# Moving TensorE's wait for the last sparse rows behind tile 0's layers in a recommendation kernel

## The diff under test

TensorE first sums the user vector of tile 1, finishes ffn1 of tile 0, starts tile 1 with its user block and runs tile 0's second layer; then comes the wait for the last sparse rows. Blocks 2 and 3 of tile 1 are now the last of its first layer. Of tile 1's two sparse blocks, ScalarE scales block 2 and VectorE block 3, where VectorE scaled both. VectorE's activations go tile by tile. One transposed block moves to another PSUM bank.

```diff
-        sparse_out = [(spare[:, 0:P], spare[0:E, P:2 * P]), (turned[:, P:2 * P], turned[0:E, 2 * P:3 * P])]
+        sparse_out = [(spare[:, 0:P], spare[0:E, P:2 * P]), (turned[:, P:2 * P], mid[0:E, 0:P])]
...
+        sparse_scaled = sem("sparse_scaled")
...   TensorE
                 nc.tensor.matmul(user_t[1], late_rows[:, j, :], inv_diagonal[:, 1, :], start=(j == 0), stop=False)
-                if j == 0:
-                    turn_sparse(1)
             pe.wait_ge(part_ready, 4)
             nc.tensor.matmul(user_t[1], rescaled_sum[:, :], inv_diagonal[:, 1, :], start=False, stop=True).then_inc(user_done, 1)
             pe.wait_ge(sparse_copied, 2)
             ffn1(0, 3, stop=True).then_inc(ffn1_done, 1)
-            for c in (2, 3):
-                pe.wait_ge(sparse_copied, c + 1)
-                ffn1(1, c)
             pe.wait_ge(user_copied, 2)
-            ffn1(1, 0, stop=True).then_inc(ffn1_done, 1)
+            ffn1(1, 0)
             pe.wait_ge(low_weights_ready, 1)
-            for t in range(TILES):
-                second_layer_of(t)
-            for t in range(TILES):
-                score_of(t)
+            second_layer_of(0)
+            turn_sparse(1)
+            score_of(0)
+            pe.wait_ge(sparse_scaled, 1)
+            ffn1(1, 2)
+            pe.wait_ge(sparse_copied, 3)
+            ffn1(1, 3, stop=True).then_inc(ffn1_done, 1)
+            second_layer_of(1)
+            score_of(1)
...   ScalarE
             copy_user(1)
+
+            act.wait_ge(sparse_turned, 2)
+            normalised(x[2][:, P:2 * P], 2, sparse_out[1][0], 0, P).then_inc(sparse_scaled, 1)
             act.preload_act_table(ACT.Sigmoid)
...   VectorE
-            for c in (2, 3):
-                sparse_features(1, c)
-            for t in range(TILES):
-                activation1(t)
-            for t in range(TILES):
-                activation2(t)
+            activation1(0)
+            activation2(0)
+            sparse_features(1, 3)
+            activation1(1)
+            activation2(1)
```

## The program it belongs to

```python
seq_embed  = concat([emb_seq[i][seq_inputs[:, :, i]] for i in range(2)])      # B x 40 x 128
item_embed = concat([emb_seq[i][item_inputs[:, i]] for i in range(2)])        # B x 128
other_info = concat([dense_inputs] + [emb_sparse[i][sparse_inputs[:, i]] for i in range(3)])
info = concat([q, seq_embed, q - seq_embed, q * seq_embed])                   # q = item_embed, broadcast
h = sigmoid(info @ att_W1 + att_b1)
h = sigmoid(h @ att_W2 + att_b2)
att = softmax(where(seq_inputs[:, :, 0] != 0, (h @ att_Wf + att_bf)[..., 0], NEG_INF))
user_info = einsum('bl,bld->bd', att, seq_embed)
x = batch_norm(concat([user_info, item_embed, other_info]))                   # 128 + 128 + 8 + 192 features
x = prelu(x @ ffn_W1 + ffn_b1, ffn_a1)                                        # -> 80
x = prelu(x @ ffn_W2 + ffn_b2, ffn_a2)                                        # -> 40
return sigmoid(x @ out_W + out_b)
```

## Baseline

| | us |
|---|---|
| median of three executions | 280.01 |
| the profiled execution, its own time | 279.64 |
| its span (slowest core, core 0) | 277.9 |
| GpSimd busy | 236.1 (85%) |
| TensorE busy | 143.2 (52%) |
| spans of the eight cores | 276.4 to 277.9 |

### Profiler output for the unedited kernel

One profiled execution on the slowest core, in us unless ns is written; L12 is line 12 of the kernel. 1 busy time (PEld: TensorE's weight loads), 2 busy tenths in 40 slices (PEclk: granted clock), 3 DMA queues, 4 the chain that ended last, 5 costly groups with the idle time before them and its releaser, 6 DMA issues.

```text
span 277.9 us, 1491 instructions; the slowest of 8 cores (276.4 to 277.9 us)
## 1 busy us (share of the span) xinstructions
PE 143.2 (52%) x413; PEld 62.6 (23%) x415; DVE 60.3 (22%) x182; ACT 47.6 (17%) x90; POOL 236.1 (85%) x344
## 2 busy tenths in 40 slices
PE   1114562646364562636455463637456273849657
PEld 1001221221212121211312122121222132224345
DVE  4000101101010110101010113355060135401453
ACT  1000101112010101111011105112110120212323
POOL 4898898989898989898989898898989898989850
PEclk9999997557575556565575555655555777777797
DMA  3211101111111111011111111111110111011120
GB/s 90 20 24 20 24 19 24 19 23 19 24 21 23 20 22 20 21 21 21 24 19 24 19 24 19 24 21 24 20 24 19 23 19 25 19 22 23 20 17 1
DMA packets 5761, 6.28 MB, mean 23 GB/s; under 512 B 2764, under 2 KB 2904, under 8 KB 5752
## 3 DMA queue, kind: packets, MB, share of 16 engines
q0 software_dynamic: 5440, 5.58, 11.7%
q1 hardware_dynamic: 312, 0.60, 0.8%
HBM read 6.17 MB, written 0.00 MB: 22 GB/s over the span
## 4 chain that ended last, share of the span: by engine, by line
POOL 84%; issue 10%; DMA 2%; PE 2%; POOLq 0%; DVE 0%; ACT 0%
POOL hist L267 55%; POOL idle L266 26%; POOL items L267 1%; POOL sparse_rows L267 1%; DMA sparse_rows<-sparse_table,idx 1%; DMA raw<-index 1%; PE ffn L325 0%; POOLq L81 0%; PE late_bank L410 0%; PE pre L336 0%; PE early_bank L325 0%; PE late_bank L414 0%; PE turned L329 0%; PE early_bank L343 0%; ACT score L513 0%
## 5 line engine op out<-in xcount | busy, mean ns | idle before, releaser
L267 POOL DMA_INDIRECT hist<-table,idx x160 | 152.5, 953 | 26.4 <-issue 26.4
L266 POOL MEMSET idle<- 128x384 uint8 x170 | 74.0, 435 | 3.4 <-DVE idx L530 3.3
L289 PE MATMUL turned<-packed,hist 128*128 128x128 f32 x80 | 22.0, 427 | 70.6 <-DMA hist<-table,idx 70.6
L572 DVE TENSOR_TENSOR prod_t<-turned,item_t 128x512 f32<-128x512 f32 (+1 forms) x21 | 14.0, 667 | 143.2 <-ACT hist_t L436 143.2
L295 PE MATMUL pre<-hist_t,w_hist 128*80 128x512 f32 (+1 forms) x42 | 39.4, 1040 | 10.9 <-ACT hist_t L436 10.9
L297 PE MATMUL pre<-prod_t,packed 128*80 128x512 f32 (+1 forms) x42 | 35.9, 955 | 0.0
L302 PE MATMUL mid<-hidden,packed 80*64 80x256 f32 (+1 forms) x84 | 17.3, 500 | 26.2 <-ACT hidden L439 26.2
L289 PEld LDWEIGHTS turned<-packed,hist 128*128 128x128 f32 x80 | 14.1, 213 | 73.7 <-DMA hist<-table,idx 73.7
L436 ACT COPY hist_t<-turned 128x512 f32<-128x512 f32 (+1 forms) x21 | 11.9, 565 | 103.1 <-PE turned L289 103.1
L439 ACT ACTIVATE hidden<-pre,half_b 80x512 f32<-80x512 f32 (+1 forms) x21 | 13.9, 663 | 83.5 <-DVE pre L578 83.5
L578 DVE TENSOR_TENSOR pre<-pre,item_part 80x512 f32<-80x512 f32 (+1 forms) x21 | 14.1, 670 | 57.7 <-PE pre L297 57.7
(11 more groups left out here) (121 smaller groups left out, 55.7 us busy)
## 6 DMA issues: line engine op xcount, KB each, us to landing
hist<-table,idx POOLq DMA_INDIRECT x160, 2.5
packed<-weights SPq DMA_DIRECT2D x1, 448.0 KB, 4.3
raw<-index SPq DMA_DIRECT2D x1, 127.5 KB, 2.4
sparse_rows<-sparse_table,idx POOLq DMA_INDIRECT x6, 3.4
items<-table,idx POOLq DMA_INDIRECT x4, 3.3
y<-dense_t SPq DMA_DIRECT2D x2, 1.0 KB
dense_raw<-dense_t SPq DMA_DIRECT2D x1, 8.0 KB
x<-dense_t SPq DMA_DIRECT2D x1, 1.0 KB
```

Of the source, the lines that this page charges most:

```text
L266: nc.gpsimd.memset(idle[:, next(turn_of), :], 0)
L267: gp.indirect_dma_start(rows, None, source, bass.IndirectOffsetOnAxis(ap=column, axis=0)).then_inc(landed, 16)
L289: last = nc.tensor.transpose(turned[:, j * P:(j + 1) * P], hist[:, t, (first + j) * D:(first + j + 1) * D], ident)
L572: return nc.vector.tensor_tensor(to[:, 0:size * P].rearrange("p (l b) -> p l b", b=P), source[:, 0:size * P].rearrange("p (l b) -> p l b", ...
```

## On the chip

New time over old: 0.9964, so close to no change.

The changed kernel takes 279.16 us, median of six executions (278.91 to 279.52). The kernel before took 280.15 us in the six beside and before them (279.96 to 280.54). The ratio is 0.9964, 95% interval 0.9951 to 0.9977, so the change saves 1.0 us, with an interval of 0.6 to 1.4. The profiled execution took 279.1 us, its span is 277.3.

A forecast was written before the change was run, and what follows sets the result against it. Core 0's store, bound by TensorE's program order, comes 2.0 us earlier, but GpSimd's final DRAIN to 276.85 plus 0.2 lets 0.85 through; 0.75 us was taken off, giving 279.25 us, range 278.8 to 279.9.

The forecast's parts named there:

- The work moved: TensorE's wait for tile 1's sparse rows, core 0: about 2 us of work moves into idle time; store at about 274.4, 2.0 us earlier.
- the other side: Tile 0's second layer delays the transposes about 1 us at 1.2 GHz; store past 276.9, time about 280.6 us; slower 0.03.
- What bounds the end: Program end, core 0: GpSimd's final DRAIN lasts to 276.85, rest at about 277.05, so 0.85 us arrives instead of 2.0.
- The size: Whole kernel: 0.85 us on core 0, taken as 0.75 us off, to 279.25 us; faster by over 0.2% at 0.66.
- the cut: From 0.85 us on core 0 to 0.75 us, since in timed executions the slowest core need not have the late store.
- The clock: Tile 1's store: 2.0 us earlier on core 0, about 0.7 earlier on cores whose clock already stays at 2.4 GHz.
- The 0.7 us for the cores at 2.4 GHz: Tile 1's store on cores whose clock already stays at 2.4 GHz: about 0.7 us earlier.
- a tail at 1.2 GHz: TensorE falling to 1.2 GHz in the tail: the forecast still holds, since the store has some 1.2 us of room.

## Afterwards

### Why the prediction was right

**The work moved.** The prediction held that the user vector and tile 0's layers fit into TensorE's wait and that the store on core 0 would come at about 274.4 us, 2.0 us earlier. It came at 274.41, 1.94 us earlier; VectorE's step on tile 1 was put at 272.1 and came at 272.13. That is core 0; on four other cores tile 0's layers did not fit into the wait, as told below under the other side.

**What bounds the end.** It held that less than half of the 2.0 us arrives, since GpSimd's final DRAIN ends at 276.85 on core 0 and the program 0.2 us later. The main cause of the measured 1.0 us is this: on the cores where the store of the scores came late, it moves from behind the end of GpSimd's DRAIN to ahead of it, and only the part up to that end counts. The floor is shown: with all of tile 1's work behind its last sparse rows left out the stores came 1.7 to 3.1 us earlier still, and the time stayed at 278.99 us against 279.16; with the last three gathers left out as well it fell to 276.75 us, although TensorE's work was the same. The changed kernel is GpSimd's 170 gathers plus a DRAIN that ends 9.0 us after the last of them.

By the Trainium skill, page "Perfetto Trace Analysis", section "Sequencer-only Instruction (DRAIN, etc)", the profiler's start for such an instruction lies after its wait for semaphores. By that the DRAIN's 18.35 us, of which 9.0 lie behind the last gather, are no wait for another engine's signal; the runs agree so far as it kept its length, 18.32 to 18.40 us in the profiled executions of all kernels with 170 gathers, wherever TensorE's work stood.

**The size.** It took 0.85 us from core 0 and cut it to 0.75 with the argument that the slowest core of another execution need not be one with a late store; measured 1.0 (0.6 to 1.4). Both lie in the interval, and the cut had no row behind it. Other executions point the other way: in 25 of the kernel before, the span of the slowest core has a median of 278.4 us (277.0 to 279.3), half a us above the 277.9 of the profiled one; in the six of the changed kernel it is 277.35 (277.1 to 277.7), and the difference is 1.05. Core 0 itself went from 277.9 to 277.3 and not to 277.05, because its DRAIN began 0.2 us later in this execution. That 0.75 came near 1.0 is therefore partly luck: one execution was taken for all, and it was one of the shorter ones, 279.64 us against a median of 280.01.

**The clock.** The prediction put the gain of the store at 2.0 us where TensorE ran at 1.2 GHz behind the wait and at 0.7 where it ran at 2.4 GHz. It told the 2.0 as work moved into idle time and didn't say that most of it is the clock, which is the step that it had in part wrong. In the kernel before, cores 0, 3, 5 and 6 stood idle for 2.15 to 2.35 us, then the granted clock fell to 0.50, 1.2 GHz, and the store came 5.9 us after the transposes instead of 4.4. With six bf16 matmuls put into that idle time and no work moved, the clock stayed at 1.00, the store came after 4.4 us, and the kernel took 279.03 us, as little as with the change. The Trainium skill, page "TensorE: Matmul & The Clock Gate", section "What's actually happening", has the clock fall when TensorE is idle and knows just these two levels. The windows behind the wait show 0.50 and 1.00 and the transitions between them, but core 5 of the changed kernel fell to 0.50 by 271.9 us with no idle gap between matmuls over 0.4 us in the two microseconds ahead, and there the trace does not agree. So the change has two effects on core 0's store, some 1.5 us by the clock (5.9 against 4.4 us from transposes to store) and some 0.4 by the shorter work at 2.4 GHz (4.4 against 3.97). The DRAIN lets only about the first 0.9 of them through, so the 0.4 can't be seen once the clock stays up. That the clock alone is enough is shown; how much the shorter work would give at 1.2 GHz wasn't tried.

The 0.7 us for the cores at 2.4 GHz was too much: 0.4 us from transposes to store, and not even that where the transposes start late. From the last gather's end to the store, cores 1, 2 and 7 took 6.8 us in the kernel before and 7.0 to 7.4 in the changed one; core 4, the other core at 2.4 GHz behind the wait, went from 7.1 to 6.5. The DRAIN hides this too.

**The other side.** The prediction's route to a slower kernel was tile 0's second layer holding up the transposes by about 1 us on a core at 1.2 GHz, with the store past 276.9 us. Its first step happened. On cores 2, 6 and 7 of the changed kernel, at 1.2 GHz until between 267.7 and 268.7 us, the transposes started 3.0 us after the last gather's end, and on core 1, at 2.4 GHz but late with the history, 3.4 us, where the other four cores show 2.4 to 2.5. The store did not go past 276.9: it went 3.97 us after the transposes, at 274.96 us at the latest, and 0.4 to 0.8 us of room were left on these cores. In the kernel with ScalarE copies ahead of the last activation, the slowest core shows the same thing with 4.5 us; by the estimate from its rows it would have ended 0.7 us behind the DRAIN without the copies. So the route is open; by that estimate it costs some tenths of a us in some executions, and not the 1 us of the prediction's 280.6. ScalarE's table load of 1.28 us was no part of it: it began at 271.39 on core 0 and was over well before the last score at 274.11. Core 5 fell to 0.50 shortly before 271.9 us, in the tail itself: 4.82 us from transposes to store, 0.85 more than the others, and still 0.5 us of room, as the prediction said of a tail at 1.2 GHz.

**What stays open.** ScalarE's scaling of block 2 wasn't undone alone. It runs beside VectorE's, 0.46 against 0.40 us, ahead of an end that leaves 0.4 to 1.4 us of room in the profiled execution, so no effect on the time is to be expected, but that is argued and not measured.

### What to carry to other kernels

Before counting what an earlier store is worth, look at the end of the program on each core, the DRAINs and SyncE's last wait: an engine whose queue ends late is a floor that the chain of waits doesn't show, here 0.9 us below the end of the slowest core. Then read the cores side by side: the same instructions took 5.9 us on four of them and 4.4 on the others, which said that the clock, and not the order, was most of the loss, and a few matmuls on zeros in the wait brought it back as well as the new order. And measure the start of what waited from the event it waits for, here from the last gather's end: work moved ahead of a wait can outlast it, by 0.6 to 1.0 us on four of the eight cores here. What is left to gain lies with GpSimd: with tile 1's tail already left out, which alone gained nothing, three gathers fewer took another 2.2 us.

### What the runs showed of the hardware

- GpSimd's last DRAIN took 18.32 to 18.40 us with 170 gathers and 18.07 to 18.08 with 167. It starts in GpSimd's queue while nine to ten microseconds of gathers are still to run, and ends 8.8 to 9.1 us after the last. The other engines' DRAINs on line 81 of core 0 took 518 ns (VectorE), 448 (TensorE), 296 (ScalarE) and 7 (SyncE) in the kernel before. GpSimd's is the one that bounds this kernel.
- The idle time after which the clock fell lies close to that after which it did not: of the kernel before, core 1 stood idle for 2.08 us and kept 1.00, core 5 for 2.15 us and fell to 0.50. And core 5 of the changed kernel fell to 0.50 in its tail with no idle gap between matmuls over 0.4 us in the two microseconds ahead. Between 264 and 266 us its TensorE had been busy for 0.79 us, against 1.20 to 2.00 on the other seven:

```profile
264.00:266.00 2.00, 0.79 (x8) 0.75 (x8) 0.59 (x3) 1.29 (x4) 1.83 (x4) 1.00 0.26 24
...
270.00:271.00 1.00, 0.98 (x7) 0.43 (x7) 0.50 (x2) 0.65 (x2) 0.00 (x0) 1.00 0.00 0
271.00:272.00 1.00, 0.62 (x5) 0.39 (x5) 0.45 (x2) 1.00 (x1) 0.00 (x0) 0.86 0.00 0
272.00:273.00 1.00, 0.97 (x4) 0.48 (x4) 0.04 (x1) 0.36 (x2) 0.00 (x0) 0.50 0.00 0
```

These are windows of core 5 of the changed kernel, with the columns given above; the clock is the last number but two. They don't explain why it fell there.
- Where TensorE stood waiting for them, the last sparse rows could be transposed 2.3 to 2.7 us after GpSimd was through with the last gather, in the kernel before, in the changed one and in the one with matmuls on zeros.
